# Order of a load, a store and a copy in the attention loop, and fewer filler products before the last stage

**Profile.** One profiled execution on the slowest core, in us unless ns is written; L12 is line 12 of the kernel. 1 busy time (PEld: TensorE's weight loads), 2 busy tenths in 40 slices (PEclk: granted clock), 3 DMA queues, 4 the chain that ended last, 5 costly groups with the idle time before them and its releaser, 6 DMA issues.

```text
span 2413.5 us, 51645 instructions
## 1 busy us (share of the span) xinstructions
PE 2332.0 (97%) x18976; PEld 1518.0 (63%) x18977; DVE 1153.0 (48%) x2341; ACT 1068.9 (44%) x2049; POOL 304.7 (13%) x466
## 2 busy tenths in 40 slices
PE   5999999998999899999999999999999999989998
PEld 2444588885888544444444888888544444447886
DVE  6554355444888543333332454545344444444444
ACT  3554355442677443333332444433344454446662
POOL 0000000002444000000000111111000000004556
PEclk9999999999999999999999999999999999989999
DMA  3231011001343231121110233342111111012434
GB/s 123 88 101 56 27 53 48 35 18 46 92 96 91 63 129 61 44 79 44 35 44 35 93 113 117 113 135 94 58 53 36 35 35 35 35 37 72 129 97 125
DMA packets 165292, 170.22 MB, mean 71 GB/s; under 512 B 98932, under 2 KB 143348, under 8 KB 156164
## 3 DMA queue, kind: packets, MB, share of 16 engines
q1 hardware_dynamic: 139300, 80.35, 11.4%
q0 software_dynamic: 20720, 72.47, 8.9%
q10 hardware_dynamic: 5104, 15.12, 2.0%
HBM read 107.57 MB, written 50.86 MB: 66 GB/s over the span
## 4 chain that ended last, share of the span: by engine, by line
PE 94%; DVE 2%; ACT 2%; issue 1%; DMA 1%; SPq 1%; POOL 0%; DVEq 0%; POOLq 0%
PE ps L769 32%; PE ps L787 25%; PE ps L1044 14%; PE ps L1163 4%; PE ps L1175 4%; PE ps L1033 3%; PE ps L872 3%; PE ps L904 2%; PE ps L856 1%; PE ps L966 1%; PE ps L885 1%; PE ps L889 1%; PE ps L1058 1%; PE ps L915 1%; PE ps L936 0%
## 5 line engine op out<-in xcount | busy, mean ns | idle before, releaser
L769 PE MATMUL ps<-xh,arena 128*128 (+1 forms) x5376 | 894.1, 309 | 18.5 <-DVE xh L1608 10.4
L787 PE MATMUL ps<-misc,arena 128*128 128x256 f16 (+2 forms) x4128 | 715.7, 309 | 11.2 <-DVE misc L1799 6.9
L769 PEld LDWEIGHTS ps<-xh,arena 128*128 (+1 forms) x5376 | 516.8, 98 | 292.5 <-issue 25.9
L787 PEld LDWEIGHTS ps<-misc,arena 128*128 (+1 forms) x4128 | 394.1, 98 | 228.5 <-issue 9.6
L1803 DVE SCALAR_TENSOR_TENSOR misc<-ps,misc 128x256 f16<-128x256 f32 (+1 forms) x464 | 248.0, 535 | 493.0 <-ACT misc L1275 491.1
L1275 ACT ACTIVATE misc<-ps 128x256 f16<-128x256 f32 (+1 forms) x464 | 218.8, 472 | 525.2 <-PE ps L769 525.2
L1044 PE MATMUL ps<-arena 128*128 128x512 f16 x1536 | 337.2, 379 | 0.0
L1044 PEld LDWEIGHTS ps<-arena 128*128 128x128 f16 x1536 | 148.0, 98 | 172.8
L2061 DVE TENSOR_TENSOR arena<-misc,arena 128x512 f16<-128x512 f32 x128 | 88.6, 692 | 228.5 <-ACT arena L1414 228.4
L1797 DVE TENSOR_TENSOR arena<-ps,misc 128x256 f32<-128x256 f32 (+1 forms) x200 | 101.8, 509 | 147.6 <-ACT misc L1271 146.7
L1271 ACT ACTIVATE misc<-ps 128x256 f32<-128x256 f32 (+1 forms) x200 | 90.4, 452 | 169.0 <-PE ps L769 169.0
(11 more groups left out here) (284 smaller groups left out, 2119.7 us busy)
## 6 DMA issues: line engine op xcount, KB each, us to landing
wstage<-in_m_w POOLq DMA_DIRECT2D x16, 1024.0 KB, 5.8
parts_d<-misc POOLq DMA_DIRECT2D x64, 256.0 KB, 2.5
arena<-src_d SPq DMA_DIRECT2D x64, 256.0 KB, 3.8
src_d<-misc SPq DMA_DIRECT2D x24, 512.0 KB, 3.1
arena<-parts_d ACTq DMA_DIRECT2D x12, 1024.0 KB, 7.9
wstage<-in_c_wi POOLq DMA_DIRECT2D x6, 1024.0 KB, 6.2
wstage<-in_r_w POOLq DMA_DIRECT2D x5, 1024.0 KB, 5.2
cshare_d<-misc SPq DMA_DIRECT2D x8, 512.0 KB, 3.1
```

The lines of the kernel that those rows point to most:

```text
L769: last = mm(ps[:, bank, col + c0:col + c0 + width], weight(off, half, g, wp, k * F + f * 128), xh[:, xp, k, ds(start, width)], start=(k == ...
L787: last = mm(ps[:, 4 + 2 * half + m, c0:c0 + width], weight(off, half, 2 if p.gated else 1, wp, f * D + m * 128), hid[:, st % 4, hp, c0:c0 ...
```

**Timings so far.**

- median of 3 runs: 2415.12 us (2412.92 to 2417.96)
- profiled execution: 2415.12 us, span 2413.5 us
- mean granted TensorE clock: 0.99
- TensorE busy: 2332.0 us, 97% of the span
- ScalarE / VectorE / GpSimd busy: 44% / 48% / 13%
- chain that ended last: TensorE 94%, DMA 1%, SP queue 1%
- filler products L856 before the last stage: 50, from 2381.42, for 10.96 us
- last store of an expert's output issued: 2389.7 us
- first product of the last stage L1199: 2392.22 us
- GpSimd low part of y L452: 753.43, 2.03 us
- first projection of the next turn: 756.71 us

**Task.**

```python
x = x + attn_ref(cond_ref(x, itok, ...), ...)      # 16 heads of 16, causal softmax
x = x + ffn_ref(cond2_ref(x, itok, ...), ...)      # router, top 2 of 8 experts

def attn_ref(x, Wq, bq, Wk, bk, Wv, bv, Wo, bo):
    q, k, v = heads(x @ Wq.T + bq), heads(x @ Wk.T + bk), heads(x @ Wv.T + bv)
    scores = einsum('bhqd,bhkd->bhqk', q, k) / sqrt(hd)
    attn = softmax(where(causal, scores, -inf))
    return (attn @ v) @ Wo.T + bo

def ffn_ref(x, ...):
    h = relu(relu(x @ rW1 + rb1) @ rW2 + rb2)
    scales = softmax(h @ rW3 + rb3)
    # each token goes to its top 2 experts, up to a capacity; the outputs are weighted and summed
```

**Patch.** In the attention loop the SP queue now issues the store of x1 ahead of the loads of xin, the store waits for the low part of x1 in xh (x1_lo) and not only for x1, and the loads have no wait of their own. ScalarE copies the high part of y after the second half of the exponentials and after the high part of x1, no longer between the two halves of the exponentials. Before the last stage 38 filler products run, not 50.

```diff
             def xin_load(c):
-                if c >= 1:
-                    sp.wait_ge(s["x1"], c)
                 for j in range(GB):
                     load_x(xin[:, :, j * S:(j + 1) * S], c * GB + j).then_inc(s["xin_in"], 16)
 
             def x1_store(c):
-                sp.wait_ge(s["x1"], c + 1)
+                sp.wait_ge(s["x1_lo"], c + 1)
                 for k in range(KC):
                     sp.dma_start(x1_d[:, c * GB:(c + 1) * GB, k, :], x1[:, k, :].rearrange("p (b n) -> p b n", b=GB)
                                  ).then_inc(s["x1_out"], 16)
...
                     exsh(i + 3)
+                if 0 <= i - 2:
+                    x1_store(i - 2)
                 if 0 <= i - 1 < NA:
                     xin_load(i - 1)
-                if 0 <= i - 2:
-                    x1_store(i - 2)
...
-            keep_clock(2, 50)
+            keep_clock(2, 38)
...
                     fn(rden, ps[:, 7, :], ACT.Copy).then_inc(s["den_out"], 1)
-                if i + 2 < NA:
-                    y_high(i + 2)
                 if 0 <= i < NA:
                     exponentials(i, 1)
                 if 0 <= i - 2 < NA:
                     act.wait_ge(s["x1"], i - 1)
                     fn(xh[:, 0, :, ds((i - 2) * CH, CH)], x1, ACT.Copy, scale=SX).then_inc(s["x1_hi"], 1)
+                if i + 2 < NA:
+                    y_high(i + 2)
```

**After the run.** Run time went up by 1.3%.

The changed kernel takes 2448.0 us, median of 4 runs (2443.0 to 2449.2), against 2416.5 us before (4 runs): a ratio of 1.0129, 95% interval 1.011 to 1.0147, or 31.5 us more. A second measurement gave 2440.8 us (2435.5 to 2446.1) against 2415.1, ratio 1.0113 (1.0085 to 1.014). The profiled execution took 2434.1 us (span 2432.5), less than any of the timed ones of its set; that difference turned out to matter. L1969 writes x1 (L1971 before), and L1392 is the high part of x1, L1396 before.

The account below looks back on a forecast made before the run. TensorE was taken to set the 13.26 us attention turn, with the change closing a 14.6 us loop; 18 us over about 14 turns, less 3 to 4, and at most 0.5 from the tail gave +14: 2429 us, range 2419 to 2438.

Parts of the forecast that it names:

- The loads land too late, and close a loop: Attention turn: xin lands some 8.2 us after x1_lo; with 6.39 us for the rest, 14.6 us, 1.3 over the period.
- 18 us for the loop, less 3 to 4 for slack and absorbed stalls: Attention loop: the larger loop over about 14 turns gives 18 us, less 3 to 4 for first slack and TensorE stalls.
- The late y makes a second loop of 1.1 us a turn: Attention loop: y's high part 2.3 us later, GpSimd's low part 2 us after, about 1.25 us slack; 1.1 us a turn.
- The tail gives back at most 0.5 us: Before the last stage: 12 filler products of 0.21 us go, but the last store limits the gain to 0.5 us.
- The store's landing: Before the last stage: the last store is issued only at 2389.7, so cutting fillers gives back at most 0.5 us.

**Why the direction was right and the size wrong.**

The forecast was 2429 us, 14 us over the kernel before; the kernel took 2448.0 us against 2416.5, 31.5 us more.

**Main cause.** The change makes the engines and the SP queue wait for one long loop in every attention turn: x1_lo, store of x1, loads of xin, bias copy, exponentials, high part of x1, x1_lo again. It takes 14.36 us in the turn traced where a turn took 13.26 us. From the first of the attention's bias copies to the last it is 216.9 us against 198.5, 18.4 us of the slowdown. The new order and wait of the SP queue alone, with the y copy and the 50 fillers as before, cost 28.0 us (2443.4 against 2415.4). With both changes to the attention loop and 50 fillers the kernel took 2437.2 us, and with only the store's wait put back from x1_lo to x1 it took 2422.3 us, each beside a kernel before of 2415 us. So it is the later start of the store, with the loads queued behind it, and not the order alone.

**The loads land too late, and close a loop: right.** The prediction put x1_lo to the landing of xin at 8.2 us and the rest of the loop at 6.4, together 14.6 us. The trace after has 8.08 us (750.17 to 758.25) and 6.28 us (743.89 to 750.17), 14.36, and 14.64 us as the mean of the first twelve turns. The 2.3 us that it took from the profile for a load to land is 2.2 in the trace after (median of the loads L508, issued from the SP queue). The Trainium skill, "DMA: Bandwidth & Descriptors", Anatomy of one DMA, puts the part of a transfer's time that does not depend on its size at about 2.0 us for transfers that GpSimd issues; the loads here are near that.

**18 us for the loop, less 3 to 4 for slack and absorbed stalls: this step failed.** It priced every turn alike, with a turn of 13.26 us before. The copies' stretch grew by 18.4 us, of which the last three turns took 6.4 us: as the pipeline emptied they had taken 12.08, 11.73 and 10.60 us before, and with the loop they took 15.14, 14.28 and 11.43 us. The absorption is real. Four turns had taken 14.0 to 14.7 us before, with TensorE standing still for 1.2 us inside the longest, and together they grew by only 1.0 us; the other eight grew by 11.0 us. So the first twelve turns grew by 12.0 us, and that the stretch came out at the 18 us named before the deduction is in part luck. Timed with 50 fillers, the two changes to the attention loop cost 21.8 us, more than the stretch shows. Some of that lies ahead of it: from the first y copy to the first bias copy the traces with the late y copy take 46.4 to 48.5 us, those without it 44.4 to 45.8.

**The late y makes a second loop of 1.1 us a turn: wrong in size.** Moved alone, with queue and fillers as before, the y copy lengthened an ordinary turn by 0.3 us (13.55 against 13.26), and the kernel took 2420.6 us against 2415.4. The forecast used the 2.03 us that GpSimd's low part had taken; started 0.04 us ahead of VectorE's subtraction, and no longer 0.2 us behind it, the low part takes 1.16 us. The two loops do not add: the queue's change alone, with the y copy still between the exponentials, cost 28.0 us at 14.9 us a turn on average, more than both changes together. Moving the y copy out took about 0.5 us from the loop that ruled (6.80 to 6.28 us from the bias copy to the end of x1_lo).

**The tail gives back at most 0.5 us: this step failed, and with it the range.** The store's landing was read rightly: with 38 fillers TensorE idled 2.3 us and the last stage started only 0.1 us sooner, counted from the first filler (10.7 us behind it, 10.8 before). But idle time ahead of the last stage was priced as free. With 38 fillers and nothing else changed, the traced execution has a granted clock of 0.50 from the first product of the last stage, and its 384 products take 20.6 us where they took 11.4. That kernel took 2420.35 us against 2415.43, ratio 1.0024 (1.0013 to 1.0035): 4.9 us in the wrong direction, a term of the sum mis-sized by over 5 us and of the wrong sign. Without it the kernel would have stayed just inside the forecast range of 2419 to 2438 us: with both loop changes and 50 fillers it took 2437.2 us. By the Trainium skill, "TensorE: Matmul & The Clock Gate", Part 1, a clock gate lets the array run at half rate or full rate, set by how busy it has been; these traces agree on the two levels, 0.50 and 1.00, and the fall follows 2.3 us without a product. It does not come every time: both traced executions of the changed kernel have the same gap and kept 1.00. By their mean clocks, one of ten executions with only the fillers cut and three of nine of the changed kernel escaped. The profiled execution of the changed kernel, 2434.1 us, is one of them, and so says too little of the median, 2448.0.

**What stays open.** The loop changes (21.8 us) and the filler (4.9 us in the median, 6.5 us in the traced execution) account for 26.7 to 28.3 of the first measurement's 31.5 us and for all of the second's 25.6. Executions of the changed kernel at the lower mean clock are about 10 us above the others, of which a halved last stage explains 6 to 7. The rest may be more time at half clock around the end of attention. In a window of 40 us there the granted clock was 0.91 before and 0.79 in the changed kernel's traced execution, and with the queue's change alone and 50 fillers the executions still spread from 2440.4 us at a mean clock of 0.988 to 2447.1 at 0.985. But no execution of the changed kernel at the lower clock was traced, so this is argued and not shown. A prediction of 14 us with the right mechanism for the loop thus fell short because the emptying pipeline's turns made the loop cost more than it was given after the deduction, and because the tail cost time.

**What to carry to other kernels.**

Before a wait is moved in a queue's program order, follow the whole loop that it closes, across engines and back to itself one turn later, and compare its length with the turn: with one buffer each for xin and x1, 3.4 us of later start (x1 to x1_lo) used up the slack and the rest was paid in every turn. Compare it with the turns at the end too: as the pipeline emptied the turns had become shorter and the loop had not, so the last three of fifteen paid a third of the 18.4 us. Filler products that end when the awaited data lands are not waste to be trimmed to the last one; price the work behind an idle gap at half clock too, and look at the mean clocks of all executions, as one profile may show the rarer outcome (here three of nine). And find which of several loops is the longest, since shortening or lengthening another one changes little.

**What the runs showed of the hardware that was not expected.**

A gap of 2.3 us in TensorE's work, in front of the last stage, could cost the clock: in the traced execution with 38 fillers the products behind it ran at 0.50 throughout and took 20.6 us, with TensorE busy for 20.59 of them, where they had taken 11.4. Behind the same gap, the two traced executions of the changed kernel kept 1.00. By the mean clocks of all, the fall came in most executions.

The rows of GpSimd and VectorE overlap, but their times fit two engines that took turns. Before, VectorE's subtraction (L1910) starts first, and GpSimd's (L452) is the long one:

```profile
753.22 1.22 DVE L1910 TENSOR_TENSOR arena<-misc,arena 128x1024 f16<-128x1024 f32 x1
753.43 2.03 POOL L452 TENSOR_TENSOR arena<-arena 128x512 f16<-128x512 f32 x1 [2.78 <-ACT arena L1340]
```

After, GpSimd's starts 0.04 us sooner, and takes 1.15 us, and VectorE's same operation takes 2.19:

```profile
750.05 1.15 POOL L452 TENSOR_TENSOR arena<-arena 128x512 f16<-128x512 f32 x1 [5.11 <-ACT arena L1338]
750.09 2.19 DVE L1908 TENSOR_TENSOR arena<-misc,arena 128x1024 f16<-128x1024 f32 x1
```

In both, the second ends about one undisturbed duration behind the end of the first (755.46 is 1.02 us after 754.44; 752.28 is 1.08 us after 751.20). This fits the Trainium skill, "SBUF — State Buffer", "SBUF: two separate sides", by which a VectorE operation with two inputs in SBUF, as L1910 has, and a GpSimd operation that reads SBUF share a pair of ports that goes to the one that starts first, for its whole instruction. So a duration read from the profile is that of its neighbourhood: on this reading about 1.0 of the 2.03 us of the low part (753.43 to 754.44) was waiting, and reordering ScalarE changed who waited.
